# Cross attentions: the turned probabilities come out of a second score product instead of transposes

**Profiler page.** One profiled execution on the slowest core, in us unless ns is written; L12 is line 12 of the kernel. 1 busy time (PEld: TensorE's weight loads), 2 busy tenths in 40 slices (PEclk: granted clock), 3 DMA queues, 4 the chain that ended last, 5 costly groups with the idle time before them and its releaser, 6 DMA issues. The chain is left out here.

```text
span 2679.0 us, 45332 instructions
## 1 busy us (share of the span) xinstructions
PE 2480.7 (93%) x13712; PEld 1847.0 (69%) x13712; DVE 1574.8 (59%) x4080; ACT 1255.0 (47%) x2708; POOL 1000.4 (37%) x1234
## 2 busy tenths in 40 slices
PE   7789999869999999999998789999799999999997
PEld 4367676556776767667675467776578888888886
DVE  3168787547766666666766377777445434443442
ACT  1155555318787777878778345554331111111110
POOL 0024444336666566666665324444301101110111
PEclk9889999889999999999999999999899999999998
DMA  9521222233232332423333011322241001100100
GB/s 272 153 66 58 67 89 76 89 89 102 60 107 70 95 93 67 118 65 88 82 102 115 21 59 66 99 67 85 92 119 59 28 23 51 51 20 31 51 36 16
DMA packets 129473, 207.40 MB, mean 77 GB/s; under 512 B 39902, under 2 KB 40671, under 8 KB 129263
## 3 DMA queue, kind: packets, MB, share of 16 engines
q1 hardware_dynamic: 119023, 171.36, 22.1%
q0 software_dynamic: 10240, 33.56, 3.4%
HBM read 115.87 MB, written 38.65 MB: 58 GB/s over the span
## 5 line engine op out<-in xcount | busy, mean ns | idle before, releaser
L1462 DVE CUSTOM_DVE_ANT_0 s_scores<-s_ps_score,s_mask_add 128x512 f32<-128x512 f32 x512 | 333.1, 685 | 252.9 <-PE s_ps_score L1542 244.2
L1337 POOL TENSOR_SCALAR s_probs<-s_probs,s_inv 128x512 f32<-128x512 f32 x512 | 348.3, 693 | 263.2 <-DVE s_inv L1469 262.4
L1378 ACT ACTIVATE s_probs<-s_scores,s_low_score 128x512 f32<-128x512 f32 x512 | 366.8, 721 | 88.7 <-DVE s_low_score L1462 69.3
L1387 ACT COPY s_probs_t<-s_ps_turn 128x512 f32<-128x512 f32 x512 | 271.9, 583 | 125.1 <-PE s_ps_turn L1552 125.0
L853 POOL TENSOR_TENSOR x_probs<-x_probs,x_inv 128x308 f32<-128x308 f32 x256 | 197.0, 773 | 355.5 <-DVE x_inv L971 353.8
L1721 ACT ACTIVATE m_hid<-m_ps_hid,m_b 128x512 f32<-128x512 f32 x128 | 88.3, 690 | 507.6 <-PE m_ps_hid L104 471.8
L1552 PEld LDWEIGHTS s_ps_turn<-ident,s_probs 128*128 128x128 f32 x2048 | 233.1, 142 | 107.4 <-POOL s_probs L1337 49.5
L1552 PE MATMUL s_ps_turn<-ident,s_probs 128*128 128x128 f32 x2048 | 273.7, 277 | 27.4 <-ACT s_probs_t L1387 22.1
L904 ACT ACTIVATE x_probs<-x_scores 128x308 f32<-128x308 f32 x256 | 118.0, 461 | 340.8 <-DVE x_scores L981 340.3
L1750 DVE CAST m_hh<-m_hid 128x512 fp32r<-128x512 f32 x128 | 57.0, 445 | 358.0 <-ACT m_hid L1721 358.0
L104 PE MATMUL m_ps_hid<-k_xh,k_w 128*128 128x512 f32 x768 | 251.1, 393 | 2.1 <-DVE m_w1l L569 1.2
(11 more groups left out here) (161 smaller groups left out, 5112.2 us busy)
## 6 DMA issues: line engine op xcount, KB each, us to landing
s_stack<-s_high_part SPq DMA_DIRECT2D x512, 64.0 KB, 2.0
x_after_cross<-k_res POOLq DMA_DIRECT2D x64, 256.0 KB, 2.3
norm_x<-x_after_cross SPq DMA_DIRECT2D x16, 1024.0 KB, 7.5
s_stack<-s_with_cos SPq DMA_DIRECT2D x256, 64.0 KB, 2.0
k_res<-x_after_cross SPq DMA_DIRECT2D x16, 1024.0 KB, 6.4
p_w<-L_xcond_adaLN_W SPq DMA_DIRECT2D x9, 1024.0 KB, 14.5
norm_x<-x SPq DMA_DIRECT2D x8, 1024.0 KB, 5.3
k_res<-x SPq DMA_DIRECT2D x8, 1024.0 KB, 5.4
```

The costliest lines, as they stand in the source:

```text
L1337: pool.tensor_scalar(tile, tile, inv[:, n % PR:n % PR + 1], 0.0, ALU.mult, ALU.add).then_inc(probs_done.sem, 1)
L1378: act.activation(probs[:, n % PR, :], scores[:, n % 2, :], ACT.Exp, bias=low_score[:, n % PR:n % PR + 1], scale=-1.0, accum_out=sums[:, n ...
L1387: act.copy(probs_t[:, r, 2 * i:2 * i + 2, :], turn_ps[i][:, :].rearrange("p (c n) -> p c n", c=2)).then_inc(turned_out.sem, 1)
L1462: dve.tensor_tensor_reduce(scores[:, n % 2, :], score_ps[n % 2][:, :], mask_add[:, 2 * half + n % 2, :], 1.0, BIG, ALU.add, ALU.min, low_s ...
```

**Old kernel.**

- time, median of 3 runs: 2680.51 us (2679.11 to 2683.39)
- profiled execution: 2680.69 us, span 2679.0 us
- PE busy: 2480.7 us, 93% of the span
- DVE busy: 1574.8 us, 59%
- ACT busy: 1255.0 us, 47%
- POOL busy: 1000.4 us, 37%
- chain that ended last: PE 37%, DVE 3%, issue 2%, the rest 1% or less each

**Task.**

```python
q = (norm(x) @ Wq + bq).reshape(B, 512, 16, 32)     # bq only in the first
scores = einsum('bqhd,bkhd->bhqk', q, k) / sqrt(32) # k, v from the 77 context tokens
scores = where(mask, scores, finfo.min)             # only in the second
attn = softmax(scores, axis=-1)
out = einsum('bhqk,bkhd->bqhd', attn, v).reshape(B, 512, 512)
x = x + (out @ Wp + bp)                             # second: x + gate * (out @ co_W)
```

**Modification.** Queries and keys are kept as a stack of fp32r parts, per head: rows 0 to 31 query high, 32 to 63 query high, 64 to 95 query low, against key high, key low, key high; row 96 is one against the mask. So one single-pass product of 97 rows per head replaces the fp32 product over four padded heads and the mask product of the second layer. The scores are negated (the query weights carry minus the scale). After the sum of exp, the logarithm of the sum less the minimum makes a level for each query and head; it is split in high and low, transposed for a group at once, and brought by DMA into rows 97 and 98 of the query stack. A second product with keys and queries exchanged gives the turned scores with the level in them, and ScalarE's exp of it writes the turned probabilities. Transposes of probabilities, the reciprocal and the division fall away. Application of the norm and two of four low parts of x go from VectorE to GpSimd. The order of the steps is new, and the head and attend stages lag more.

```diff
-TURN_LAG = HG + 2
-ATTEND_LAG = TURN_LAG + HG
+KP, KQ = 3 * HD + 1, 3 * HD + 3
+LOG_LAG, LEVEL_LAG, HEAD_LAG, ATTEND_LAG = HG, HG + 1, 2 * HG, 3 * HG
...
# prologue: keys kept as high and low parts
+                if i < 8:
+                    dve.tensor_tensor(keys_low[:, n, :], acc[i % 2][:, 0:4 * L], keys[:, n, :].bitcast(F32), ALU.subtract).then_inc(k_low, 1)
...
# SyncE
+            def stack_query(b, m):
+
+                wait_apart(sp, c.head_mm.sem, c.head_mm.at(b - 1 + off, HG * m + HG))
+                for n, (part, ready) in enumerate(((qh, c.query_high), (qh, c.query_high), (ql, c.query_low))):
+                    wait_apart(sp, ready.sem, ready.at(b + off, m + 1))
+                    sp.dma_start(qst[HD * n:HD * n + HD, HG * m:HG * m + HG, :].bitcast(F32), part[m % 2][:, :].bitcast(F32)).then_inc(c.query_in[m].sem, 16)
+
+            def stack_level(b, g):
+                wait_apart(sp, c.level_out.sem, c.level_out.at(b + off, g + 1))
+                sp.dma_start(qst[KP:KQ, HG * g:HG * g + HG, :].rearrange("o r n -> o (r n)").bitcast(F32), level_rows[:, g % 2, :]).then_inc(c.level_in[g].sem, 16)
...
# GpSimd
-                pool.tensor_tensor(heads4(probs[:, n, :]), heads4(probs[:, n, :]), per_head(inv[:, n, :]), ALU.mult).then_inc(c.probs.sem, 1)
...
+            for g in range(NG):
+                pool.memset(qst[KP - 1:KP, HG * g:HG * g + HG, :].bitcast(F32), 1.0).then_inc(rows_set, 1)
+                filled += 1
+                pool.wait_ge(rows_set, filled)
...
+                    for t in (2 * i, 2 * i + 1):
+                        pool.tensor_scalar(bf["x"][:, t, :], bf["x"][:, t, :], bf["mv"][:, t, 0:1], bf["rstd"][:, t:t + 1],
+                                           ALU.subtract, ALU.mult).then_inc(nm.normed.sem, 1)
...
# ScalarE
+                act.preload_act_table_set("natural_log_exp_and_others")
...
-                act.copy(probs_t[h // HG % 2][:, h % HG, :], turn_ps[h % 2][0:L, :]).then_inc(c.turned_out.sem, 1)
...
+                act.activation(logs[:, g % 2, :, :], sums[:, g % 2, :, :], ACT.Ln).then_inc(c.logged.sem, 1)
...
+                act.copy(level_rows[:, g % 2, :], head_ps[bank][0:2 * HG * TT, 0:P]).then_inc(c.level_out.sem, 1)
...
+                act.activation(probs_t[g % 2][:, r, :], head_ps[bank][0:L, :], ACT.Exp, scale=-1.0).then_inc(c.head_out.sem, 1)
...
# VectorE
-                dve.reciprocal(inv[:, n, :], sums[:, n, :]).then_inc(c.inverted.sem, 1)
...
+                    dve.tensor_tensor(ql[m % 2][:, :], dense[m % 2][:, :], qh[m % 2][:, :].bitcast(F32), ALU.subtract).then_inc(c.query_low.sem, 1)
...
-                dve.tensor_reduce(mx[:, n % 2, :], raw, AX_X, ALU.max).then_inc(c.row_max.sem, 1)
...
+                dve.tensor_reduce(least, raw, AX_X, ALU.min).then_inc(c.least.sem, 1)
...
+                dve.tensor_tensor(level[:, :, :], logs[:, g % 2, :, :].rearrange("p t r -> p r t"), low[:, g % 2, :, :].rearrange("p t r -> p r t"),
+                                  ALU.subtract).then_inc(c.level.sem, 1)
...
+                dve.tensor_copy(made[:, 0], level[:, :, :]).then_inc(c.level_high.sem, 1)
...
+                dve.tensor_tensor(made[:, 1], level[:, :, :], made[:, 0].bitcast(F32), ALU.subtract).then_inc(c.level_low.sem, 1)
...
# TensorE
-                last = pe.matmul(score_ps[n % 2][:, 0:GL], queries[par][:, g, t * P:(t + 1) * P], keys[par][:, g, :],
-                                 start=True, stop=layer == 0)
-                if layer == 1:
-                    last = pe.matmul(score_ps[n % 2][:, 0:GL], ones[:, :], mask_add[:, :, :, :].rearrange("o b h t -> o (b h t)")[:, bass.ds(b * GL, GL)],
-                                     start=False, stop=True)
+                for r in range(HG):
+                    last = pe.matmul(score_ps[n % 2][:, r * LP:(r + 1) * LP], qst[0:KP, HG * g + r, t * P:(t + 1) * P], kst[par][0:KP, HG * g + r, :],
+                                     start=True, stop=True)
...
-                for t in range(TT):
-                    last = pe.transpose(turn_ps[h % 2][0:L, t * P:(t + 1) * P], probs[:, 4 * g + t, r * L:(r + 1) * L], k.ident[:, :])
...
+                pe.transpose(head_ps[bank][:, 0:P], levels[g % 2][:, :].bitcast(F32), k.ident[:, :]).then_inc(c.level_mm.sem, 1)
...
+                pe.matmul(head_ps[bank][0:L, :], kst[par][:, h, 0:L], qst[:, h, :], start=True, stop=True).then_inc(c.head_mm.sem, 1)
```

More of the change, by code:

```diff
@@ L35 @@
 NG = NH // HG
-GL = HG * L
+LP = L + 1
 FF = 4 * D
@@ L338, in _ @@
             dve.tensor_copy(k.norm_bufs["mod"][:, :, :, :], k.mod[0][:, :, :, 0:1]).then_inc(k.norm.mod_done.sem, 1)
+            dve.wait_ge(small_in, 16 * 5)
+            keys_low_out(8)
             norm_apply(dve, k.norm, k.norm_bufs, 0)
-            dve.wait_ge(small_in, 16 * 5)
+            for i in range(9, 16):
+                keys_low_out(i)
             for i in range(len(vtiles), 2 * len(vtiles)):
@@ L629, in __init__ @@
         self.added = count("added", TT)
-        self.stored = Count(nc, ctx, "x_stored", TT, 16, base=0)
+        self.stored = [Count(nc, ctx, f"x_stored{t}", 1, 16, base=0) for t in range(TT)]
 def cross_phase(nc, k, c, layer, src, dst):
@@ L668, in cross_phase @@
-        dense, score_ps, turn_ps = [ps(f"dense{n}") for n in range(2)], [ps(f"score{n}") for n in range(2)], [ps(f"turn{n}") for n in range(2)]
+        scores, exps = sb("scores", [P, 4, HG, L]), sb("exps", [P, 4, HG, L])
+        low, sums, logs = (sb(x, [P, 2, TT, HG]) for x in ("low", "sums", "logs"))
+        level = sb("level", [P, HG, TT])
+        levels = [sb(f"levels{n}", [P, P], F32R) for n in range(2)]
+        level_rows = sb("level_rows", [2 * HG * TT, 2, P])
+        probs_t = [sb(f"probs_t{n}", [L, HG, S]) for n in range(2)]
@@ L669, in cross_phase @@
+        att = sb("att", [P, 2, 2, NG, S], F32R)
+        ah, al = [att[:, n, 0] for n in range(2)], [att[:, n, 1] for n in range(2)]
+        bq = sb("bq", [P, 2, NG])
+        dense, score_ps, head_ps = [ps(f"dense{n}") for n in range(2)], [ps(f"score{n}") for n in range(2)], [ps(f"head{n}") for n in range(2)]
         att_ps, out_ps = ps("att"), ps("out")
-        bq_in, keys_zeroed, mask_done = (k.shared.enter_context(nc.semaphore(f"x{layer}_{x}")) for x in ("bq_in", "keys_zeroed", "mask_done"))
@@ L679, in cross_phase, with group_at @@
         following = k.qkv_weights if layer == 0 else k.up_weights
-        def heads4(ap):
-            return ap.rearrange("p (h t) -> p h t", h=HG)
         def per_head(ap):
             return ap.unsqueeze(2).broadcast_to([P, HG, L])
+        def group_at(b, n, lag):
+            g = (n - lag) // HG
+            return (b, g) if g >= 0 else (b - 1, g + NG)
         block = k.block
-        def schedule(eng, weights, score, turn, query, query_out, attend, attend_out, norm_in, norm, project, project_out, next_weights):
-            def entry(b, par, before, after, after2):
-                for n in range(STEPS):
[L697 to L716, removed]
-                    if after2:
[L718 to L722, removed]
-            if layer == 0:
-                for n in range(STEPS):
-                    norm(0, n)
-            weights(0)
@@ new lines, in schedule, with step, mine, par_of @@
+        def schedule(eng, weights, query, query_out, norm_in, norm_turn, norm_full, norm_high, norm_low, score, log, level, level_mm, level_out,
+                     head, head_out, attend, attend_out, project, project_out, next_high, next_low):
+            def step(b, par, n, before, before2, after, table, run=True):
+                def mine(b2):
+                    return b2 is b or before
+                def par_of(b2):
+                    return par if b2 is b else 1 - par
+                for back, t, half in (table[m] for m in (n - 1,) if m in table):
+                    if half and (before if back == 1 else before2):
+                        project_out(b - back, t)
+                b2, g = group_at(b, n, ATTEND_LAG + 1)
+                if n % HG == 1 and mine(b2) and g < NG:
+                    attend_out(b2, g, par_of(b2))
+                if run:
+                    for ahead, m, half in (QUERY_AT[x] for x in (n - 1,) if x in QUERY_AT):
+                        if half and (not ahead or after):
+                            query_out(b + ahead, m)
+                    for ch in X_FULL_AT.get(n, ()):
+                        norm_full(b + 1, ch)
+                    for ch in X_HIGH_AT.get(n, ()):
+                        norm_high(b + 1, ch)
+                b2, g = group_at(b, n, LEVEL_LAG)
+                if n % HG == 1 and mine(b2) and g < NG:
+                    level(b2, g)
+                if run:
+                    score(b, n, par)
+                b2, g = group_at(b, n, LOG_LAG)
+                if n % HG == 0 and mine(b2) and g < NG:
+                    log(b2, g)
+                b2, g = group_at(b, n, HEAD_LAG)
+                u = n // HG * (HG + 1) + (0, 1, 3, 4)[n % HG]
```

(170 more changed lines are left out.)

494 lines of the change are left out of this document (273 added, 221 removed).

**Estimate beforehand.** TensorE was taken to set the pace in both cross attentions. 88 us saved, less 10 for VectorE's pace and level waits and 16 for starts and ends, gave 62 us less, 2619 us; range 2570 to 2670 us.

**After the run.** The edit cost 4.0% of the run time.

The changed kernel takes 2785.66 us (2783.33 to 2794.73), the kernel before 2679.81 us beside it: ratio 1.0399, 95% interval 1.0374 to 1.0424. It is 106 us slower, where 62 us less were forecast.

What follows compares the result with a forecast made beforehand.

Steps and rivals of the forecast that it cites:

- 88 us of TensorE's work saved: Both cross attentions: cheaper score, head and level products save 0.41 and 0.28 us a step, 52 + 36 = 88 us.
- 10 lost to VectorE's pace and waits: Both cross attentions: an estimated 10 us in all lost to VectorE's pace and the waits for levels.
- 16 to starts and ends: Each layer's start and end: chain of fills, stacking DMAs and longer lags cost 8 us a layer, 16 us.
- 36 and 52 less: Savings over 128 steps each: 0.28 us a step in the first cross attention, 0.41 in the second.
- 35 us for 40: Cross attentions, busy time an entry after the change: VectorE stays at 35 us while TensorE falls to 40.
- 0.42 forecast: Cross attention step: four 78-column score products, each priced like a transpose at 0.10 to 0.11 us, together 0.42 us.
- 0.23 forecast: Cross attention step: one head product after the change, priced at 0.23 us like a 512-column single-pass product.
- 0.44 us for the four transposes of a head: Cross attention step before the change: the four transposes of a head were priced at 0.44 us.
- the fills: Start and end of each layer: fills, stacking DMAs and longer lags, together put at 8 us a layer.
- The other side: TensorE waits about 1.5 us at each of 128 head groups, clock drops: over 190 us, about 2730 us; slower 0.13.

**Why the prediction was wrong.**

The forecast was 62 us less: 88 us of TensorE's work saved, 10 lost to VectorE's pace and waits, 16 to starts and ends. Measured were 106 us more.

**The main cause.** The change made TensorE's work cheaper, but put two new things between TensorE's products in every head group: transfers that stack the query parts (12 of 256 KB an entry) and, for the queries, a second round from ScalarE's high part to VectorE's low part. With the stacking transfers cut to a few values, the low parts moved behind the scores in VectorE's order, and the prologue's key slots doubled, the kernel took 2679.8 us, all 106 us less than the changed kernel (2785.7 us), against 2679.8 us before the change. Alone these gave 22, 36 and 15 us. That they give more together than the 73 us of the sum fits the lists of waits: with the transfers gone TensorE waited for the levels instead (27 us of 300 for 15), with the order mended it waited for the transfers instead (20.5 us for 9.5).

**"10 us in all lost to VectorE's pace and the waits for levels": the step that failed.** From first to last score the attentions took 24 and 26 us more, where 36 and 52 less were forecast before deductions. That is 138 us apart, not 10. Some 45 us of them are a saving put too high (next paragraph), the other 90 or so (an estimate) are waits and the slower clock that goes with them. VectorE was held against TensorE by busy time alone, 35 us for 40. Busy time was right (214 us of 300 is 35 us an entry), but it left out that VectorE stands still while ScalarE makes the high part it needs: 60 us of 300, 5 us in the kernel before. Each engine took its instructions in program order, so the level operations, minimum and subtraction stood behind that wait, the exp behind them, and the exp of the head, which frees a PSUM bank for the next head product, behind that. Three rows of VectorE show it; TensorE, idle for 1.05 us, starts the level product at 414.60:

```profile
413.35 0.69 DVE L1206 TENSOR_TENSOR x_att<-x_ps_att,x_att 128x512 fp32r<-128x512 f32 x1 [1.38 <-ACT x_att L1120]
413.95 0.18 DVE L1196 TENSOR_TENSOR x_level<-x_logs,x_low 128x16 f32<-128x16 f32 x1
...
414.54 0.48 DVE L1176 TENSOR_REDUCE x_low<-x_ps_score 128x4 f32<-128x308 f32 x1
```

Cutting VectorE's statistics by 11 us of 300 gained nothing that stands clear (2783.4 us); changing only its order gained 36 us. The Trainium skill, Perfetto Trace Analysis, section Tensor Engine Instruction (MATMUL, LD_WEIGHTS), calls the queues of ScalarE, VectorE and GpSimd strictly first in, first out; by that rule the trace agrees, since three level operations of 0.17 to 0.18 us stood behind a wait of 1.38 us for ScalarE at 413.35.

**The 88 us off TensorE's work: right direction, too high.** The new products were priced well: four score products take 0.37 us (0.42 forecast), a head product about 0.28 (0.23 forecast). But the old ones were priced too high: 0.44 us for the four transposes of a head was read where transposes of x follow; where a dense product follows they take 0.36, as here in the kernel before. That is up to 0.08 us in each of 256 steps, up to 20 us.

```profile
1651.18 0.60 PE L1059 MATMUL x_ps_turn<-ident,x_probs 128*77 128x128 f32 x4
1651.54 0.48 PE L104 MATMUL x_ps_dense<-k_xh,k_w 128*128 128x512 f32 x1
```

A rough estimate over 300 us of each attention, busy time x granted clock for each entry of 16 steps: before, 281.7 x 0.96 over 102 steps and 287.2 x 0.97 over 100 steps, 42.4 and 44.6 us; after, 264.1 x 0.94 over 97 steps and 259.4 x 0.91 over 93 steps, 41.0 and 40.6 us. That is about 43 us saved over the 8 entries of both attentions. So some half of the 88 us were there, and none of it reached the end.

**The stacking transfers had no term of their own.** They were only named among the fills. They raise the DMA engines from 0.30 to 0.73 busy, and from 85 to 144 GB/s, as the kernels without and with them show. A set lands 5.7 to 6.9 us after its issue, with a 1 MB load ahead of it about 11 us. With the low parts already moved, putting the fourth set ahead of that load changed nothing (2750.1 for 2749.5 us): the level rows behind the load then came 4 to 5 us late.

**The start: mis-sized.** 16 us were given for all starts and ends. The first query product alone came 35.2 us later, 27 of it from one gap: keys in four slots instead of eight, their stores behind 1 MB loads. The prediction did not look at the prologue, where the diff also stood. With eight slots the kernel took 2770.6 us, 15 less; most of the rest of the gap turned into a wait for a weight load. The other fills and drains added about 20 us.

**The other side: right sign, wrong mechanism.** The case for slower, given a chance of 0.13, named a wait of 1.5 us for the levels at each of 128 groups. The wait is there, about 0.9 us, but with the level product moved out of its way the kernel took 2784.5 us, the same. That its full sum (192 us of waits less 88) comes to 104 us more, beside the 106 measured, is luck.

What stays open: with the stacking transfers, VectorE's order and the key slots all changed the kernel is still at the old time and not at the 2619 us forecast. There the scores take 16 and 20 us less than before, but the first query comes 20 us later (155.5 for 135.8) and the other fills and drains take about 15 us more. The longer lags, the first two entries (which still stacked in full) and the waits left for levels (13 us of 300) were not separated.

**What to carry to other kernels.**

Before an engine's busy time is held against another's, walk one step in program order and ask what each instruction waits for; a high part on one engine and its low part on the next is a wait in the middle of the second engine's stream, and putting the low part behind what others wait for gained 36 us here. When a wait in the list is removed and comes back at the next instruction, it may be a symptom: take away two at once to find limits that run in parallel. A transfer that replaces compute needs a term in the sum, in share of the DMA engines and not in bytes. And a price read from one row is worth checking at a row with another successor.

**What the runs showed of the hardware.**

- The stacking transfers, from 128 partitions to 32, cost the DMA engines about twice as much a byte as the rest: with them cut the share is 0.30 at 85 GB/s (283 GB/s to a full share), and they add 0.43 for 59 GB/s (137 GB/s); both rates are estimates from two kernels' stretches of 300 us. The Trainium skill, SBUF — State Buffer, section Door 1, says that a transfer's bandwidth depends on how many of 16 ports its partitions reach, and by its table 32 neighbouring partitions reach 8; the trace agrees with a half, though no run here changed the partitions alone.
- GpSimd took 2078 ns for the norm's application to 128 x 512 values (subtract and multiply by a value for each partition), where VectorE took 720 ns before. It is not slow at every such operation: the kernel before multiplies 128 x 512 probabilities of the self attention by one value for each partition there in 693 ns. TensorE hardly waited for the norm: by its list of waits not at all from 150 to 600 us, and once, 1.6 us, from 1550 to 2060 us. What it cost in time was not tested by itself.

```profile
L1032 POOL TENSOR_SCALAR norm_x<-norm_x,norm_mv,norm_rstd 128x512 f32<-128x512 f32 x24 | 49.7, 2078 | 1.3 <-POOL norm_rstd L540 1.3
```

- A wait here cost more than itself. After the idle 1.60 us at 422.21 in the changed kernel, two 512-column products took 0.86 us from start to next start (426.09 to 426.95), where 0.47 is usual (430.02 to 430.48 nearly so): 1.2 GHz of the two levels of 1.2 and 2.4.

```profile
422.21 0.63 PE L1273 MATMUL x_ps_score<-x_kst,x_qst 97*128 97x78 f32 x4 [1.60 <-DMA x_qst<-x_ql]
...
426.09 1.05 PE L108 MATMUL x_ps_dense<-k_xh,k_w 128*128 128x512 f32 x2
426.95 0.63 PE L108 MATMUL x_ps_dense<-k_xl,k_w 128*128 128x512 f32 x1
...
430.02 0.62 PE L108 MATMUL x_ps_dense<-k_xh,k_w 128*128 128x512 f32 x2
430.48 0.40 PE L108 MATMUL x_ps_dense<-k_xl,k_w 128*128 128x512 f32 x1
```
